# Score products on halves of 64 rows, and a block's work in another order

## The edit

In `scores`, each head's product takes 64 rows (its own 32 and those of its neighbour, where `k_pad` is zero), in the order of heads 0, 2, 1, 3. In `scores_t`, a call makes two units, one on the upper and one on the lower 64 rows, alternately; it asks for both banks first. In a block the tasks and then the scores of the maxima stand between the two pairs of units, and the values come last. ScalarE copies a task's result between the two pairs of exponentials, and VectorE does the block's task ahead of its row maxima.

```diff
--- before.py
+++ after.py
@@ -31,6 +31,7 @@
 UNITS = G * 8
 BLOCKS = UNITS // HG
 LEAD = 5
+SIDE = (0, 2, 1, 3)
 HALVES = 2 * B
 EARLY_E = 8
 TURNS = [(e, half) for half in range(2) for e in range(EARLY_E)] + [(e, half) for e in range(EARLY_E, NEXP) for half in range(2)]
@@ -179,8 +180,8 @@
         for k in range(B * BLOCKS):
             for_act, for_dve = passing(k // BLOCKS, k % BLOCKS)
             is_max = for_dve is not None and for_dve[0] == "max_t"
-            ORDER += [("unit", HG * k), ("unit", HG * k + 1), for_dve if is_max else None, ("unit", HG * k + 2),
-                      ("unit", HG * k + 3), for_act, None if is_max else for_dve]
+            ORDER += [("unit", HG * k), ("unit", HG * k + 1), for_dve if is_max else None, for_act, None if is_max else for_dve,
+                      ("unit", HG * k + 2), ("unit", HG * k + 3)]
         ORDER = [item for item in ORDER if item]
         place = {item: n for n, item in enumerate(ORDER)}
 
@@ -630,7 +631,7 @@
                 act.wait_ge(st_full, u + 1)
                 if j % 4 == 0:
                     wait(act, pv_done, 2 * (u // HG) - 2)
-                kt, i = 2 * (j // 4), j % 4
+                kt, i = 2 * (j // 4), SIDE[j % 4]
                 act.activation(probs[:, kt:kt + 2, i, :], bank_of("unit", u).rearrange("p (k q) -> p k q", k=2), ACT.Exp,
                                scale=SCALE).then_inc(exp_done, 1)
 
@@ -687,15 +688,17 @@
             copies = {"xn_t": xn_t_copy, "k": k_out, "q": q_out, "attn_t": attn_t_copy, "x1_t": x1_t_copy, "v": v_out}
             for k in range(B * BLOCKS):
                 b, kk = k // BLOCKS, k % BLOCKS
-                for j in range(HG):
-                    exp(HG * k + j)
-                if k and k % 2 == 0:
-                    heads_copy(k // 2 - 1)
+                exp(HG * k)
+                exp(HG * k + 1)
                 task = passing(b, kk)[0]
                 if task:
                     if task == ("v", 1):
                         act.wait_ge(v_zero[1], 2)
                     copies[task[0]](task[1])
+                exp(HG * k + 2)
+                exp(HG * k + 3)
+                if k and k % 2 == 0:
+                    heads_copy(k // 2 - 1)
                 if b == B - 2 and kk == 1:
                     router_exp(0)
 
@@ -962,21 +965,22 @@
                 task, at = passing(b, kk)[1] or ("", 0)
                 if task == "max_t":
                     shift(at)
+                if task.startswith("heads_t"):
+                    normalise(at, int(task[-1]))
+                if task == "wo":
+                    residual(at)
+                if task == "logits":
+                    logits_out(at)
                 n = k + LEAD
                 if n < B * BLOCKS:
                     row_max(n)
                     if n % 4 == 3:
                         minus_max(n // 4)
-                if task.startswith("heads_t"):
-                    normalise(at, int(task[-1]))
                 if task == "wo":
-                    residual(at)
                     x1_statistics(at, 0)
                     if b == B - 1:
                         for step in range(1, 4):
                             x1_statistics(at, step)
-                if task == "logits":
-                    logits_out(at)
                 if 0 < b < B - 1 and kk == 5:
                     x1_statistics(b - 1, 1)
                     x1_statistics(b - 1, 2)
@@ -1152,28 +1156,32 @@
                 if masked:
                     for i in range(HG):
                         pe.matmul(sc[:, i, :], ident_b[:, :], maskq[:, b % 2, qt, :], start=True, stop=False)
-                for i in range(HG):
-                    tile = slice(R * i, R * (i + 1))
+                for i in SIDE:
+                    tile = slice(2 * R * (i // 2), 2 * R * (i // 2 + 1))
                     last = pe.matmul(sc[:, i, :], q_stack[tile, b % 2, g, qt * P:(qt + 1) * P], k_pad[s // 2 % KBUFS][tile, i, :],
                                      start=not masked, stop=True)
                 last.then_inc(sc_full, 1)
 
             def scores_t(u, masked):
 
-                b, g, kt, i = u // UNITS, u % UNITS // 8, 2 * (u % 8 // HG), u % HG
+                b, g, kt = u // UNITS, u % UNITS // 8, 2 * (u % 8 // HG)
                 if u % 16 == 0:
                     pe.wait_ge(qshift_ok, u // 16 + 1)
                     if masked and u % UNITS == 0:
                         pe.wait_ge(maskt_ok, b + 1)
-                bank = next_bank("unit", u)
+                pair = [(SIDE[u % HG], next_bank("unit", u)), (SIDE[u % HG + 1], next_bank("unit", u + 1))]
                 if masked:
-                    pe.matmul(bank, ident_b[:, :], maskt[:, b % 2, kt:kt + 2, :].rearrange("p k q -> p (k q)"),
-                              start=True, stop=False)
+                    for _, bank in pair:
+                        pe.matmul(bank, ident_b[:, :], maskt[:, b % 2, kt:kt + 2, :].rearrange("p k q -> p (k q)"),
+                                  start=True, stop=False)
                 for s in range(2):
-                    last = pe.matmul(bank[:, s * NQ:(s + 1) * NQ],
-                                     k_pad[u // 8 % KBUFS][:, i, (kt + s) * P:(kt + s + 1) * P],
-                                     q_shift[:, u // 16 % 2, g % 2, :], start=not masked, stop=not masked or s == 1)
-                last.then_inc(st_full, 1)
+                    for i, bank in pair:
+                        tile = slice(2 * R * (i // 2), 2 * R * (i // 2 + 1))
+                        last = pe.matmul(bank[:, s * NQ:(s + 1) * NQ],
+                                         k_pad[u // 8 % KBUFS][tile, i, (kt + s) * P:(kt + s + 1) * P],
+                                         q_shift[tile, u // 16 % 2, g % 2, :], start=not masked, stop=not masked or s == 1)
+                        if s:
+                            last.then_inc(st_full, 1)
 
             def values(n, kt):
 
@@ -1215,19 +1223,8 @@
                     for_act, for_dve = passing(k // BLOCKS, k % BLOCKS)
                     name, at = for_dve or ("", 0)
                     scores_t(HG * k, masked)
-                    scores_t(HG * k + 1, masked)
                     if name == "max_t":
                         transpose_max(at, next_bank(name, at))
-                    if k + LEAD < B * BLOCKS:
-                        scores(k + LEAD, masked)
-                    scores_t(HG * k + 2, masked)
-                    scores_t(HG * k + 3, masked)
-                    if k % 2:
-                        values(k // 2, 0)
-                        values(k // 2, 1)
-                    elif k:
-                        values(k // 2 - 1, 2)
-                        values(k // 2 - 1, 3)
                     if for_act:
                         tasks[for_act[0]](for_act[1], next_bank(*for_act))
                     if for_dve == ("logits", 0):
@@ -1236,6 +1233,15 @@
                         transpose_heads(at, int(name[-1]), next_bank(name, at))
                     elif name in ("wo", "logits"):
                         tasks[name](at, next_bank(name, at))
+                    if k + LEAD < B * BLOCKS:
+                        scores(k + LEAD, masked)
+                    scores_t(HG * k + 2, masked)
+                    if k % 2:
+                        values(k // 2, 0)
+                        values(k // 2, 1)
+                    elif k:
+                        values(k // 2 - 1, 2)
+                        values(k // 2 - 1, 3)
                     if k == B * BLOCKS - 3:
                         pe.wait_ge(max_done, B * BLOCKS)
                         transpose_weights(0, [banks[:, 2, :], banks[:, 3, :]])
```

## What the kernel has to compute

```python
x = x + tanh(g_xattn) * mha(layernorm(x), ctx, ctx, mask)       # 16 heads, D = 8
    # scores = q @ k.T / sqrt(8); softmax over 512 keys; attn @ v; Wo
x = x + tanh(g_ffn) * experts(layernorm(x))                     # router, top 4 of 16
    # hidden = gelu(x @ w1 + b1); out += (hidden @ w2 + b2) * weight
```

## The kernel as it stood

| | |
|---|---|
| median of 3 runs | 483.56 us (483.06 to 484.73) |
| the profiled execution | 480.52 us |
| its span in the trace | 478.7 us |
| busy: PE / PEld / DVE / ACT / POOL | 428.6 / 299.4 / 374.7 / 319.0 / 143.8 us |
| granted TensorE clock, mean | 0.989 |

### One profiled run, no edit

One profiled execution on the slowest core, in us unless ns is written; L12 is line 12 of the kernel. 1 busy time (PEld: TensorE's weight loads), 2 busy tenths in 40 slices (PEclk: granted clock), 3 DMA queues, 4 the chain that ended last, 5 costly groups with the idle time before them and its releaser, 6 DMA issues.

```text
span 478.7 us, 8158 instructions
## 1 busy us (share of the span) xinstructions
PE 428.6 (90%) x2908; PEld 299.4 (63%) x2908; DVE 374.7 (78%) x483; ACT 319.0 (67%) x483; POOL 143.8 (30%) x255
## 2 busy tenths in 40 slices
PE   4248899999999999999988999979999999999993
PEld 2024465656656556566555667756788888888882
DVE  5568866877878778788988149999788888888885
ACT  2313757767677676777747765876677777777771
POOL 6331244347547475457157440100000000000000
PEclk9999989999999999999989999999999999999998
DMA  8555644533464725656072075205265642323102
GB/s 270 175 148 163 171 120 134 146 105 106 129 201 146 227 79 165 181 155 209 24 221 110 2 233 214 88 1 176 74 195 192 201 137 88 93 110 103 48 0 90
DMA packets 42745, 64.96 MB, mean 136 GB/s; under 512 B 9696, under 2 KB 21360, under 8 KB 42512
## 3 DMA queue, kind: packets, MB, share of 16 engines
q1 hardware_dynamic: 41440, 63.75, 42.6%
q10 hardware_dynamic: 1264, 0.67, 0.5%
HBM read 47.49 MB, written 17.69 MB: 136 GB/s over the span
## 4 chain that ended last, share of the span: by engine, by line
PE 67%; DVE 20%; issue 4%; DMA 3%; ACT 3%; POOL 1%; SPq 1%; DVEq 0%; ACTq 0%; POOLq 0%
PE banks L1281 16%; PE banks L1173 11%; PE banks L1187 10%; DVE maxes L821 10%; PE banks L1157 6%; PE banks L1270 5%; PE banks L1268 5%; PE banks L1269 5%; DVE probs L1000 2%; DVE k_pad L1004 2%; PE banks L1081 2%; PE banks L1085 2%; DMA k_rows<-k_lo 1%; PE banks L1126 1%; DMA q_stack<-q_rows 1%
## 5 line engine op out<-in xcount | busy, mean ns | idle before, releaser
L821 DVE TENSOR_REDUCE maxes<-banks 128x4 f32<-128x2048 f32 x64 | 146.4, 2288 | 38.0 <-PE banks L1157 37.9
L634 ACT ACTIVATE probs<-banks 128x512 f32<-128x512 f32 x256 | 138.1, 601 | 44.5 <-PE banks L1173 42.9
L1173 PE MATMUL banks<-q_shift,k_pad 128*128 128x256 f32 x512 | 102.0, 319 | 4.6 <-ACT q_all L612 3.3
L1173 PEld LDWEIGHTS banks<-q_shift,k_pad 128*128 128x128 f32 x512 | 73.3, 197 | 28.5 <-issue 10.3
L1000 DVE TENSOR_TENSOR probs<-probs,v_one 128x1024 f32<-128x1024 f32 x64 | 78.3, 1225 | 13.5 <-ACT probs L706 12.4
L712 ACT ACTIVATE k_pad<-probs 128x1024 fp32r<-128x1024 f32 x64 | 68.0, 1062 | 29.3 <-PE banks L1281 18.2
L1004 DVE TENSOR_TENSOR k_pad<-probs,k_pad 128x1024 fp32r<-128x1024 f32 x64 | 78.9, 1233 | 7.3 <-ACT k_pad L712 1.8
L706 ACT ACTIVATE probs<-banks,b 128x1024 f32<-128x1024 f32 x64 | 71.3, 1116 | 17.2 <-PE banks L1270 17.2
L1187 PE MATMUL banks<-probs,v_one 128*32 128x256 f32 x1024 | 70.3, 393 | 0.0
L1281 PE MATMUL banks<-k_pad 128*128 128x512 f32 x192 | 49.6, 395 | 4.3 <-DVE k_pad L1004 4.3
L1281 PE MATMUL banks<-k_pad,w_hi 128*128 128x512 f32 x128 | 45.6, 397 | 0.1
(11 more groups left out here) (141 smaller groups left out, 505.0 us busy)
## 6 DMA issues: line engine op xcount, KB each, us to landing
v_one<-expert_weights SPq DMA_DIRECT2D x32, 512.0 KB, 3.7
k_pad<-k_rows SPq DMA_DIRECT2D x128, 64.0 KB, 2.4
k_rows<-k_hi SPq DMA_DIRECT2D x16, 256.0 KB, 3.0
q_stack<-q_rows SPq DMA_DIRECT2D x32, 128.0 KB
w_raw<-in_experts SPq DMA_DIRECT2D x16, 256.0 KB, 4.2
k_pad<-w_kept SPq DMA_DIRECT2D x16, 256.0 KB, 5.0
w_kept<-w_hi SPq DMA_DIRECT2D x12, 256.0 KB, 3.7
w_kept<-w_lo SPq DMA_DIRECT2D x12, 256.0 KB, 4.3
```

The lines of the kernel that those rows point to most:

```text
L634: act.activation(probs[:, kt:kt + 2, i, :], bank_of("unit", u).rearrange("p (k q) -> p k q", k=2), ACT.Exp, scale=SCALE).then_inc(exp_done, 1)
L821: dve.tensor_reduce(maxes[:, b % 2, qt, g, :], sc, AX_X, ALU.max).then_inc(max_done, 1)
L1173: last = pe.matmul(bank[:, s * NQ:(s + 1) * NQ], k_pad[u // 8 % KBUFS][:, i, (kt + s) * P:(kt + s + 1) * P], q_shift[:, u // 16 % 2, g % 2 ...
```

## Timing with the edit

The edit cost 2.2% of the run time.

The changed kernel takes 493.96 us (median of 4 runs, 489.19 to 496.12), the kernel before in the same comparison 483.31: a ratio of 1.0217, 95% interval 1.0169 to 1.0265. It is slower, outside the predicted range and on the side that the prediction gave one chance in five. The profiled execution took 492.47 us, its span is 490.7 us. A ratio here counts the fast executions of its comparison alone, a median all of them, so the ratio is not always the quotient of the two medians beside it.

A forecast was written before the change was run, and what follows sets the result against it. TensorE was taken to bound attention: 0.46 us saved a block less some 0.2 for scores, net 0.25, 2 us a batch; 1.4 counted over about six batches, some 9 us, giving 474.5 us, range 464 to 485.

The forecast's parts named there:

- one chance in five: The whole kernel comes out slower than before: chance 0.20, against 0.70 for faster by over 0.3% and 0.10 for within 0.3%.
- Products on different rows run side by side: In TensorE's units, two heads on two halves need about 0.24 us a pair, 0.23 less, twice a block.
- The longer time: A change of tile height before the values shows as 0.68 us instead of 0.47, about 0.21 a change.
- Scores take some 0.2 us more: TensorE's scores fall from four at a time to two, costing some 0.2 us more a block.
- TensorE bounds the kernel: Through the attention stage TensorE is the bound, VectorE's row maxima close behind; net 0.25 us a block, 2 us a batch.
- the forecast 28.4: Length of an attention batch of eight blocks: 29.8 us before, less the 1.4 us counted as arriving.
- The 0.46 us saved: Saving a block on TensorE from two pairs of units on halves, 0.23 us each.
- The task behind the transposed maxima: In the two blocks with transposed maxima, a task (up to 1.1 us for values' projection) stands between them and the scores.
- A pair needs two banks at once: A pair of units needs two of three banks free at once; a reason not all the gain arrives, no size given.
- Slower, near 489 us: If VectorE's loop becomes the bound: 0.2 us more for each of 64 scores and 1.5 a batch behind tasks, less slack.

## Afterwards

### Why the prediction was wrong

The main cause of the loss is that the loop between VectorE's maxima and TensorE's scores got longer, while the forecast counted TensorE's own time. VectorE's maxima of one block must end before the scores of the next may overwrite their banks, and the next maxima wait for those scores. Two parts of the change lengthen this loop. The first is the 64-row scores, which run two heads at a time instead of four: they take 0.73 us of TensorE's time instead of 0.51, and an ordinary step of the maxima takes 3.12 instead of 2.89. With this one edit alone made to the kernel before, the time was 490.8 us beside 483.7, and a batch (eight blocks) took 31.1 us instead of 29.8. The second is the task that now stands behind the transposed maxima. It adds 0.94 us to one step of each batch. With either part undone in the changed kernel the loss was nearly gone: 485.0 us with scores on 32 rows and 482.9 with the task ahead of the transposed maxima, against 494.0. No run undoes both. Of the 1.2 us that scores on 32 rows give back in a batch at full clock, 1.0 lies in one step, where a small VectorE operation took 0.19 us instead of 0.97; that term is taken up in the last step below.

The Trainium skill, "TensorEngine Tiling (Array Packing)", section "Key Properties", says that tiles operate independently and can run products in parallel; the trace agrees, at 0.51 us for four heads on four tiles and 0.73 for four heads on two.

The steps of the prediction, in turn:

- *Products on different rows run side by side, so a pair of units saves about 0.23 us.* Right: behind a product of another tile shape a pair now takes 0.43 to 0.48 us where it took 0.67. (The longer time goes with the product ahead of the pair and not, as the prediction read it, with the values behind it: the pair of 0.47 us is also followed by another tile height.)
- *Scores take some 0.2 us more.* Right in size: 0.22.
- *TensorE bounds the kernel, so a net of 0.25 us a block on TensorE is time gained, 2 us a batch.* This is the step that failed. Most of the net did arrive: in a batch at full clock TensorE was busy for 26.79 us instead of 28.36, which is 0.20 a block. But it was idle for 3.47 us instead of 1.42, and the batch came out at 30.3 us instead of the forecast 28.4. The 0.46 us saved and the 0.2 us lost were summed as if both lay on one path; the saving was on TensorE's own queue, the loss on VectorE's loop.
- *The task behind the transposed maxima costs up to 1.1 us in two blocks.* The mechanism was right and weighed too little. The values' projection put 0.94 us between the transposed maxima and the scores, so that step rose from 3.96 to 4.92 us. With the task put ahead of the maxima in the changed kernel it fell to 3.98 and the whole kernel to 482.9 us. By itself the order costs nothing: with the new order and the old products the kernel took 480.4 us, no slower than before. It costs only together with the longer scores, and so undoing either one gives back nearly all.
- *A pair needs two banks at once.* Named, but given no price. In the old order it is a cost of its own: with the pairs of units alone put into the kernel before, the time was 488.0 us, with 26.4 us of TensorE's waits ahead of the units instead of 4.6. In the changed kernel these waits are 5.3 us, so they are hardly a part of the measured loss.
- *Slower, near 489 us, if VectorE's loop becomes the bound.* The loop did become the bound, and the time went 5 us further. Two terms of about that size were in no step of the prediction. One is a small VectorE operation on the way to the transposed maxima, which took 0.93 to 0.97 us instead of 0.19 once in each of five batches in mid-attention. With the new order and the old products this happened in one batch, and that batch took 0.8 us more; five times that is an estimated 4 us. The other is the clock. In four of the five batches the granted clock fell to 0.50 (1.2 GHz) for a few us, after TensorE had waited 1.99 us for the transposed maxima, and such batches took 30.9 to 31.7 us where the undisturbed one took 30.3. Together that is an estimated 4.5 us of the profiled execution (155.8 us for the five batches, less 5 x 30.26). In the same batches before, the clock stayed at 1.00, with TensorE busy 57 of 60 us there and 53 after. The Trainium skill, "TensorE: Matmul & The Clock Gate", section "What's actually happening", says that the throttled clock is the default and activity releases it; this trace agrees so far that the clock fell to 0.50 after the idle time. The undisturbed batch had a like wait (2.03 us), and no run here isolates what spared it. How the loss divides between these terms and the loop's own length stays open: no run takes one of them away alone.

The lead was left out of the sum as well: the scores ahead of the first blocks take 1.22 us instead of 0.80, and the sixth maxima start 2.8 us later. With scores on 32 rows in the changed kernel they start 0.9 us later.

### What to carry to other kernels

Before adding what one edit saves and what another costs, ask on which loop each lies: time saved on the busiest engine's queue does not pay for time added between two engines that wait for each other, even where the busiest engine is at 95%. Read that loop step by step and not by its mean: the maxima and the wait behind them, 2.29 + 0.61 = 2.90 us, were only 78% of the mean step of 3.72, yet some steps took just 2.89 us and had nothing to spare. Put filler work ahead of the wait that it can cover, not behind it: the same task cost 0.94 us on one side of the transposed maxima and nothing on the other. And expect an edit to move what runs beside what: a small VectorE operation took 0.93 us where one of GpSimd began 0.15 us ahead of it, and 0.19 where that one began 0.02 us behind.

### What the runs showed of the hardware

Less work on TensorE came with a slower TensorE: busy time fell by 8.6 us, and the granted clock fell to 0.50 in batches where it had stayed at 1.00. It also fell in three of five batches with the task ahead of the maxima, so the cure of the time was not a cure of the clock.

A small VectorE operation that writes 16 columns (the low part of the negated maxima) took 0.19 us throughout mid-attention (60 to 240 us) in the kernel before. In the changed kernel it took 0.93 to 0.97 us in one of its two places in each batch. In each such case, and in the seven like it in three other kernels with the new order, an operation of GpSimd (the conversion of a mask) had begun 0.11 to 0.16 us ahead of it and ended 0.03 or 0.04 us ahead of its end. Where the VectorE operation began 0.01 or 0.02 us ahead of GpSimd's, it took 0.19. No run moves GpSimd's work to test that it is the reason. Of these twelve long cases eight were followed by a fall of the clock.

The mean granted clock of a whole run does not rank these kernels. The first scores take 1.22 us in the changed kernel both with the task behind the transposed maxima and with it ahead, but from 20 to 44 us the recorded clock is 1.00 in the one trace and 0.50 in the other.
